# The order of the score, value and side matmuls in a two-stage attention kernel

**Trace summary.** One profiled execution on the slowest core, in us unless ns is written; L12 is line 12 of the kernel. 1 busy time (PEld: TensorE's weight loads), 2 busy tenths in 40 slices (PEclk: granted clock), 3 DMA queues, 4 the chain that ended last, 5 costly groups with the idle time before them and its releaser, 6 DMA issues.

```text
span 949.6 us, 24138 instructions
## 1 busy us (share of the span) xinstructions
PE 837.3 (88%) x9731; PEld 372.2 (39%) x9744; DVE 323.5 (34%) x945; ACT 783.4 (83%) x913; POOL 221.8 (23%) x359
## 2 busy tenths in 40 slices
PE   5689898999999999999999999999999999994261
PEld 2343434344443444343443444443434434443130
DVE  3712625311521006210052332363331553324642
ACT  1477788899999999999999989999989999981540
POOL 3741221111110110000022333132333032331342
PEclk9798999999999999999999999999999999996575
DMA  7975210201020432800100000210001010000101
GB/s 251 267 234 166 90 46 1 90 2 46 15 77 1 102 79 74 239 1 2 46 13 18 2 2 20 56 40 1 3 2 29 4 37 3 1 14 17 39 1 39
DMA packets 34355, 51.58 MB, mean 54 GB/s; under 512 B 4032, under 2 KB 14656, under 8 KB 34240
## 3 DMA queue, kind: packets, MB, share of 16 engines
q1 hardware_dynamic: 32704, 46.30, 17.2%
q0 software_dynamic: 1536, 3.67, 1.3%
HBM read 29.12 MB, written 20.84 MB: 53 GB/s over the span
## 4 chain that ended last, share of the span: by engine, by line
PE 75%; DVE 9%; ACT 8%; issue 4%; DMA 2%; POOL 1%; POOLq 0%; SPq 0%; ACTq 0%; DVEq 0%
PE ps L475 70%; ACT probs L855 6%; PE ps L480 3%; PE ps L730 2%; ACT squares_blockdiag L892 1%; DVE ln_stats L1056 1%; DVE ln_newton L1049 1%; DMA early_late<-in_sin 1%; DMA z_rows<-y_sorted,slot_numbers 1%; POOL z_rows L1006 1%; DVE ln_newton L1051 1%; DVE ln_newton L1050 0%; DMA y_sorted<-early_late 0%; DVE z_rows L1065 0%; DVE squares_blockdiag L1330 0%
## 5 line engine op out<-in xcount | busy, mean ns | idle before, releaser
L855 ACT ACTIVATE probs<-ps 128x1024 f32<-128x1024 f32 (+3 forms) x832 | 740.0, 1008 | 71.7 <-PE ps L475 68.5
L475 PE MATMUL ps<-probs,values 128*9 128x256 f32 (+1 forms) x6528 | 431.8, 378 | 1.9 <-DVE q_rotated L1188 1.6
L475 PE MATMUL ps<-query_rows,key_rows 32*128 32x512 f32 (+3 forms) x1664 | 303.1, 488 | 25.2 <-ACT probs L855 19.8
L475 PEld LDWEIGHTS ps<-probs,values 128*9 128x9 f32 x6528 | 143.8, 91 | 187.1 <-issue 87.4
L475 PEld LDWEIGHTS ps<-query_rows,key_rows 32*128 32x128 f32 x1664 | 127.2, 184 | 223.8 <-ACT probs L855 111.6
L965 POOL TENSOR_SCALAR_AFFINE_SELECT probs<-probs 128x256 f32<-128x256 f32 x128 | 53.8, 421 | 244.6 <-ACT probs L855 240.5
L999 POOL COPY parts<-early_late 128x512 f32 x63 | 37.5, 632 | 142.9 <-PE ps L475 142.9
L1188 DVE COPY q_rotated<-ps 128x512 f32<-128x512 f32 x30 | 20.7, 691 | 136.2 <-PE ps L475 136.2
L978 POOL DMA_INDIRECT z_sorted<-z_rows,slot_numbers x16 | 15.7, 980 | 218.3 <-DVE slot_numbers L1318 214.6
L994 POOL COPY parts<-parts 128x512 f32 x72 | 47.9, 707 | 43.6 <-PE ps L475 38.4
L1200 DVE RECIPROCAL recip<-ps 128x16 f32<-128x16 f32 x32 | 8.2, 257 | 98.7 <-PE ps L480 98.6
(11 more groups left out here) (169 smaller groups left out, 563.2 us busy)
## 6 DMA issues: line engine op xcount, KB each, us to landing
k_scratch<-parts SPq DMA_DIRECT2D x16, 512.0 KB, 3.8
q_scratch<-parts SPq DMA_DIRECT2D x16, 512.0 KB, 5.2
query_rows<-q_scratch SPq DMA_DIRECT2D x32, 256.0 KB, 5.0
key_rows<-k_scratch SPq DMA_DIRECT2D x20, 256.0 KB, 4.8
key_rows<-k_scratch SPq DMA_DIRECT2D x16, 192.0 KB, 4.6
parts<-in_w SPq DMA_DIRECT2D x1, 2048.0 KB, 9.0
early_late<-in_w SPq DMA_DIRECT2D x8, 256.0 KB, 7.2
early_late<-z_sorted SPq DMA_DIRECT2D x4, 384.0 KB, 3.1
```

Of the source, the lines that this page charges most:

```text
L475: return nc.tensor.matmul(out, l, r, start=start, stop=stop, skip_group_check=True)
L855: nc.scalar.activation(Pr[:, t % 2, 2 * p:2 * p + 2, lo:BLK], score_banks(t, p)[:, :, lo:BLK], ACT.Exp, bias=-SHIFT[r["a"]], scale=SCALE). ...
```

**Old kernel.**

| | before |
|---|---|
| median of 3 runs | 954.03 us (952.85 to 955.06) |
| profiled execution, its own time | 951.32 us |
| its span | 949.6 us |
| TensorE matmul (PE) busy | 837.3 us, 88% |
| ScalarE (ACT) busy | 783.4 us, 83% |
| VectorE (DVE) busy | 323.5 us, 34% |
| GpSimd (POOL) busy | 221.8 us, 23% |
| chain of waits | PE 75%, DVE 9%, ACT 8% |

**Reference program.**

```python
# attention 1: causal, with rotated Q and K, over the whole sequence
scores = einsum('bhqd,bhkd->bhqk', rope(x @ wq.T), rope(x @ wk.T)) / sqrt(8)
x = layernorm(x + softmax(where(causal, scores, -inf)) @ (x @ wv.T) @ wo.T)

# feed-forward block: attention 2 (not causal), then one of 8 experts for each row
y = x + softmax(q @ k.T / sqrt(8)) @ v @ w_proj      # q, k, v = ln1(x) @ w_qkv
logits = ln2(y) @ gate_w + gate_b
out = y + (gelu(ln2(y) @ w1[argmax]) @ w2[argmax])
return layernorm(x + out)
```

**Change tried.** The scores of a pair become the unit of the stream. TensorE keeps a list of pairs whose values are still to be multiplied, and after each second pair of scores it multiplies all that are three or more pairs old. Where a side operation or the turning of a run's sums is due in a step, it is issued right behind a single pair of scores, and the count of pairs begins anew behind it; so the values of that place come later, three or more pairs together. `probs` gets six buffers of a pair (three steps) in place of four, and the exponential waits for the values six pairs back. The output projection moves from step 7 to step 6 of a block; the projections of the last block of the first attention move by up to two steps; of the expert rounds, up moves from 50 and 56 to 49 and 55, turn from five steps behind up to four, and down of rounds 3 to 5 from 51, 57 and 63 to 50, 56 and 62. GpSimd's loop over the groups is written out, and a semaphore that nothing waited for goes.

```diff
-UP_AT = (26, 32, 38, 44, 50, 56)
+KEPT = 3
+UP_AT = (26, 32, 38, 44, 49, 55)
+TURN_AT = (30, 36, 42, 48, 53, 59)
+DOWN_AT = (33, 39, 45, 50, 56, 62)
...
-    (13, 14, 16, 18, 20, 22, (25, 26, 29, 30)),
+    (15, 16, 18, 20, 22, 23, (25, 26, 29, 30)),
...
-IN_SHADE = side_order(UP_AT, 5, 7)
+IN_SHADE = side_order(UP_AT, TURN_AT, DOWN_AT)
...
-        Pr = sb("probs", [P, 2, HG, BLK])
+        Pr = sb("probs", [P, KEPT, HG, BLK])
...
-            def scores(step):
+            def scores(step, p):
...
-            def run(r, side, freed, old):
-
-                mine = [run_step(r, n) for n in range(r["k1"] - r["k0"])]
+            late = []
+
+            def late_values(newest):
+
+
+                closed = False
+                while late and 2 * late[0][0]["t"] + late[0][1] <= newest - 3:
+                    step, p = late[0]
+                    if closed and step["start"] and p == 0 and newest <= 2 * step["t"] + 3:
+                        break
+                    values(step, p)
+                    closed = step["stop"] and p == 1
+                    late.pop(0)
+
+            def run(r, side, freed, old, since):
+
                 keys_there(r)
-                for n, step in enumerate(mine):
-                    pos = r["at"] + n
-                    scores(step)
-                    if n == 0 and old:
-                        values(old[-2], 1)
-                        values(old[-1], 0)
-                    elif n == 1 and old:
-                        values(old[-1], 1)
-                    elif n == 2:
-                        values(mine[0], 0)
-                    if n >= 2:
-                        values(mine[n - 2], 1)
-                        values(mine[n - 1], 0)
-                    if n == TURN_STEP and old and old[-1]["r"]["closes"]:
-                        turn(old[-1]["r"], next((c[1:] for c in reversed(freed) if c[0] < pos), None))
-                    if n == TURN_STEP and r["last"]:
-                        general(r["a"], r["qb"], step["t"] + 1)
-                    for f in side.get(pos, ()):
-                        f()
-                return mine
+                for n in range(r["k1"] - r["k0"]):
+                    step, pos = run_step(r, n), r["at"] + n
+                    turning = n == TURN_STEP and old is not None and old["closes"]
+                    due = turning or pos in side
+                    for p in range(2):
+                        scores(step, p)
+                        late.append((step, p))
+                        since += 1
+                        if since == 1 and due:
+                            if turning:
+                                turn(old, next((c[1:] for c in reversed(freed) if c[0] < pos), None))
+                            for f in side.get(pos, ()):
+                                f()
+                            since, due = 0, False
+                        if n == TURN_STEP and r["last"] and p == 1:
+                            late_values(2 * step["t"] + p)
+                            general(r["a"], r["qb"], step["t"] + 1)
+                            since = 0
+                        if since == 2:
+                            late_values(2 * step["t"] + p)
+                            since = 0
+                return since
...
-                todo = {5: [lambda: post_turn(n - 1)], 7: [lambda: post_project(n - 1)]}
+                todo = {5: [lambda: post_turn(n - 1)], 6: [lambda: post_project(n - 1)]}
...
-                    act.wait_ge(pv, 2 * t + p + 5)
+                    act.wait_ge(pv, 2 * (t + LEAD - KEPT) + p + 1)
...
-                    events.append((end + 1, lambda r=r: evac(r)))
+                    events.append((end + 1.5, lambda r=r: evac(r)))
```

More of the change, by code:

```diff
@@ L114, in first_step, with side_order @@
     return runs_in(a, qb)[0]["t0"] if qb < NB else RUNS[-1]["t0"] + S // P if a == 2 else first_step(2, 0)
[L117 to L121, removed]
+def side_order(up, turn, down):
+    ops = [(at, name, r) for name, places in (("up", up), ("turn", turn), ("down", down)) for r, at in enumerate(places)]
     return [(SORTED_AT[n], "sorted", n) for n in range(2)] + sorted(ops)
-IN_SHADE = side_order(UP_AT, 5, 7)
-AT_END = side_order(tuple(30 + 6 * r for r in range(ROUNDS)), 8, 13)
+IN_SHADE = side_order(UP_AT, TURN_AT, DOWN_AT)
+AT_END = side_order(*(range(first, first + 6 * ROUNDS, 6) for first in (30, 38, 43)))
 OPS = len(IN_SHADE)
@@ L287, in build @@
         dch, pch = sem("dve_chain"), sem("pool_chain")
-        S_set, exp, pv, evac_done, recip, pt, normed, cut_done, cut_seen = (
-            sem(n) for n in ("scores", "exp", "values_mm", "sums_taken", "recip", "turned", "normed", "cut", "cut_seen"))
+        S_set, exp, pv, evac_done, recip, pt, normed, cut_done = (
+            sem(n) for n in ("scores", "exp", "values_mm", "sums_taken", "recip", "turned", "normed", "cut"))
         att_set, post_t, post_e, post_p, post_x = (sem(n) for n in ("att_set", "post_t", "post_e", "post_p", "post_x"))
@@ L616, in general @@
                     pe.wait_ge(s["gen_unit"], (qb + 1) * units)
-            def scores(step):
+            def scores(step, p):
                 r, t = step["r"], step["t"]
[L621 to L629, removed]
+                if 2 * t + p:
+                    pe.wait_ge(exp, 2 * t + p)
+                for hh in range(2):
+                    rows = slice((2 * p + hh) * ROWS, (2 * p + hh + 1) * ROWS)
+                    last = mm(score_banks(t, p)[:, hh, step["lo"]:BLK],
+                              KAv[rows, r["g"], step["kt"] * P:(step["kt"] + 1) * P],
+                              QAv[rows, r["qb"] % 2, r["g"], step["lo"]:BLK])
+                last.then_inc(S_set, 1)
             def values(step, p):
@@ L647, in values @@
                         w = vals[:, step["kt"], r["g"] * HG + h, :]
-                        src = Pr[:, t % 2, h, :].rearrange("k (j o q) -> k j o q", o=2, q=P)[:, first:, odd, :]
+                        src = Pr[:, t % KEPT, h, :].rearrange("k (j o q) -> k j o q", o=2, q=P)[:, first:, odd, :]
                         last = mm(sums[at:at + VW, 2 * p * P + first * P:2 * (p + 1) * P], w, src,
@@ L774, in freed_in @@
                     return [(BOUND1_AT, bound_taken, 1), (OK1_AT, flag, 1)]
-                freed = [(7, post_x, n)]
+                freed = [(6, post_x, n)]
                 if a == 2 and qb:
@@ L825, in _ @@
                 pe.wait_ge(A[1][name], NB)
-            mine = None
+            old, since = None, 0
             for a in (1, 2):
@@ L831, in _ @@
                     for r in runs_in(a, qb):
[L832 to L835, removed]
+                        since = run(r, side, freed, old, since)
+                        old = r
+            late_values(2 * (old["t0"] + S // P) + 2)
             turn(RUNS[-1], None)
@@ L851, in exps @@
                 for p in range(2):
-                    act.wait_ge(pv, 2 * t + p + 5)
+                    act.wait_ge(pv, 2 * (t + LEAD - KEPT) + p + 1)
                     act.wait_ge(S_set, 2 * t + p + 1)
-                    nc.scalar.activation(Pr[:, t % 2, 2 * p:2 * p + 2, lo:BLK], score_banks(t, p)[:, :, lo:BLK],
+                    nc.scalar.activation(Pr[:, t % KEPT, 2 * p:2 * p + 2, lo:BLK], score_banks(t, p)[:, :, lo:BLK],
                                          ACT.Exp, bias=-SHIFT[r["a"]], scale=SCALE).then_inc(exp, 1)
@@ L957, in split1, with cut @@
                 nc.gpsimd.tensor_tensor(q3[:, b, 1, :], qa[:, :], q3[:, b, 0, :], ALU.subtract).then_inc(s["q_split"], 1)
-            def cut(t, i):
+            def cut(step):
+                i = step["lo"] // P
                 for p in range(2):
-                    pool.wait_ge(exp, t * 2 + (p + 3))
-                    pool.sem_inc(cut_seen, 1)
-                    at = Pr[:, i % 2, 2 * p:2 * p + 2, i * P:(i + 1) * P]
+                    pool.wait_ge(exp, 2 * step["t"] + p + 3)
+                    at = Pr[:, step["t"] % KEPT, 2 * p:2 * p + 2, i * P:(i + 1) * P]
                     nc.gpsimd.affine_select(out=at, in_=at, compare_op=ALU.is_ge, fill=0.0, base=0,
                                             pattern=[[0, 2], [1, P]], channel_multiplier=-1).then_inc(cut_done, 1)
-            def group(qb, g):
-                for i in range(TB):
-                    cut(g * steps_of(True, qb) + (first_step(1, qb) + qb * TB + i), i)
             def rows_sent(b):
@@ L1020, in _ @@
             for qb in range(NB):
-                with pool.Fori(0, G) as g:
-                    group(qb, g)
+                for r in runs_in(1, qb):
+                    for i in range(TB):
+                        cut(run_step(r, qb * TB + i))
             for b in range(NB):
@@ L1417, in attention @@
                     route(qb - 1)
-                    due(17)
                     if qb >= 2:
```

**Estimate beforehand.** ScalarE and TensorE were taken as nearly in balance, so gain could only come from the 68.5 us of ScalarE idle time ended by TensorE; 9 + 6 + 6 - 6 = 15 us gave 939 us, range 926 to 953.

**Outcome.** Change in run time: +3.0%.

| | before | after |
|---|---|---|
| median | 952.76 us (10 runs) | 980.13 us (9 runs) |
| ratio after / before, 95% interval | | 1.0297 (1.0264 to 1.0331) |
| profiled execution's span | 949.6 us | 982.0 us |

What follows compares the result with a forecast made beforehand.

Steps and rivals of the forecast that it cites:

- the starts of runs: At the start of a run ScalarE idles 0.32 and 0.25 us; shrinking this in some 25 of 34 runs gains 9 us.
- the expert rounds: ScalarE gaps of 0.34 and 0.35 us per round, 12 us over 18 rounds; half counted, a 6 us gain.
- step 51: Where turning and check stood together, the 2.34 us gap should fall to about 0.4 in three blocks, gaining 6 us.
- exposed answers of VectorE: Neighbouring side operations lack values between them to hide VectorE's answer: some ten places at about 0.6 us cost 6 us.
- The other side as the prediction saw it: TensorE waits the full 1.05 us at every such neighbour, run starts gain nothing: about 969 us; slower given 0.15.

**Why the prediction was wrong.**

**The main cause.** Runs of steps are named below by attention (1 or 2), block of queries and group of heads (both from 0): 2.2.1 is the second attention, third block, second group. The forecast was 939 us, faster by 15 us; measured were 980.13 us against 952.76 us. The change moved VectorE's taking of a finished run's sums behind other VectorE work, and TensorE cannot begin the next run's values until it is done, because there is one bank of sums. Two lines do it: the taking is due 1.5 steps behind a run's end, not 1, and the call that carried out what is due at step 17, between the routing and the final layer norm (`due(17)`, not in the diff printed with the change), is gone. TensorE's value matmuls waited 23.5 us for the taking of sums, against 1.6 us before. With both put back and all else as changed, the kernel took 952.62 us, 0.9996 of the time before (0.9977 to 1.0015). The call at 17 accounts for 12.5 us of the loss (965.16 us with only the half step undone), the half step for 15.0 us. Done alone on the kernel before, the half step gave 982.05 us (17.5 also comes too late for the call at 17) and the missing call 966.89 us.

**The step that failed: the sum had no term for it.** The prediction added 9 us for the starts of runs, 6 for the expert rounds and 6 for step 51, and took off 6 for exposed answers of VectorE. So it weighed VectorE only as an engine that answers side operations; it names neither the half step nor the missing call, and put both at nothing without a reason. They cost 27.5 us. VectorE's program is a list of events merged with fixed points at whole steps (10, 11, 13, 17 and so on). An event at 17 is carried out before the fixed work at 17; one at 17.5 after all of it. In run 1.1.2 the work at 17 is the copying and splitting of the projections, and the run went from 13.65 to 22.28 us (14.95 us with the half step alone undone). VectorE's timeline before (start and duration in us):

```profile
109.49 0.69 DVE L1188 COPY q_rotated<-ps 128x512 f32<-128x512 f32 x1 [1.23 <-PE ps L475]
110.50 0.69 DVE L1256 COPY values<-ps 128x512 f32<-128x512 f32 x1 [0.32 <-PE ps L475]
```
and after, with the matmuls that waited:
```profile
114.32 0.69 DVE L1267 COPY values<-ps 128x512 f32<-128x512 f32 x1 [3.23 <-PE ps L476]
...
117.53 0.68 DVE L1199 COPY q_rotated<-ps 128x512 f32<-128x512 f32 x1
...
118.36 2.75 PE L476 MATMUL ps<-probs,values 128*9 128x256 f32 x24 [3.62 <-DVE q_rotated L1199]
```

In 2.2.1 and 2.3.1 the work at 17 is a layer norm. VectorE is busy only 34% of the span, and that share says nothing about this: what counted was what stood ahead of one copy of 0.68 us.

**Why a stall of 5.5 us costs 9 us.** In run 2.2.1 TensorE waited 5.51 us, and the run became 9.3 us longer. The windows of the kernel after the change show the rest (stretch and its length, busy us and instruction count of PE, PEld, DVE, ACT and POOL; then the granted clock of TensorE, the DMA share and GB/s):

```profile
636.00:643.00 7.00, 7.00 (x90) 2.81 (x90) 6.13 (x31) 6.48 (x8) 3.35 (x4) 1.00 0.09 30
643.00:649.00 6.00, 0.62 (x4) 0.19 (x2) 5.96 (x5) 2.81 (x4) 5.04 (x9) 0.69 0.25 77
649.00:654.00 5.00, 4.88 (x38) 1.51 (x38) 0.00 (x0) 1.94 (x2) 0.00 (x0) 0.50 0.20 56
654.00:657.00 3.00, 3.00 (x22) 1.45 (x24) 0.61 (x3) 1.86 (x2) 0.00 (x0) 0.50 0.00 0
657.00:664.00 7.00, 7.00 (x82) 2.54 (x70) 0.00 (x0) 5.73 (x8) 0.00 (x0) 0.87 0.00 0
```

The clock was 1.00 (2.4 GHz) while TensorE worked, fell during the idle stretch, and was 0.50 (1.2 GHz) from 649 to 657 us, with TensorE busy nearly all of that time; sixteen value matmuls took 1.90 us there against 1.05 us at the full clock. By these rows TensorE did in 7.9 busy us at half the clock what takes about 4 us at the full one; 5.5 and 4 us are 9.5 us, an estimate, against the 9.3 us measured. Over all kernels with late sums, this wait was 2.5 to 5.5 us long in 2.2.1 and 2.3.1 and made the run longer by 1.2 to 1.7 times as much. The Trainium skill ("TensorE: Matmul & The Clock Gate", section "What's actually happening") says that a gate gives the array one of two clocks, 1.2 or 2.4 GHz, by how busy it was of late; this trace agrees, with 0.50 behind 5.51 us of idling and 1.00 before it.

**The forecast gain of the stream was not there either.** With VectorE's order put back, what is left of the change is the new stream, and it was forecast to bring 15 us; it brought none within 0.2%.
- The starts of runs were put down for 9 us, 0.36 us in each of 25 runs. The mechanism is right: after the change ScalarE worked through the starts of 2.0.3 (at 445.2 us) and 2.1.0 (at 474.6 us) without a gap,

```profile
415.10 71.79 ACT L869 ACTIVATE probs<-ps 128x1024 f32<-128x1024 f32 x78 [0.17 <-PE ps L476]
```

  and in quiet runs the size is roughly so (2.0.2 went from 29.39 to 29.10 us). But only eleven runs are quiet, 3.7 us in sum by the starts of the exponentials in the profiled executions. Run 2.1.2 became 2.4 us longer.
- The expert rounds and step 51 were put down for 6 us each, because ScalarE idled there. For the expert rounds the prediction saw that TensorE is nearly full and counted half; the runs gave nothing. The two windows below (same columns) are the third and fourth run of the third block of attention 2, first in the kernel before:

```profile
656.70:725.90 69.20, 65.99 (x904) 29.87 (x900) 21.90 (x40) 62.54 (x70) 22.65 (x37) 1.00 0.02 6
```
and in the kernel after the change with VectorE's order put back:
```profile
659.10:728.10 69.00, 65.71 (x910) 29.18 (x902) 21.94 (x39) 62.67 (x71) 23.88 (x38) 1.00 0.03 8
```

  TensorE works 66 of 69 us in both, and in both ScalarE waits about as long for it:

```profile
ACT probs L855 <- PE ps L475: 6.5, 11, 2.3
```
```profile
ACT probs L869 <- PE ps L476: 6.2, 11, 1.5
```

  The gap of step 51, the longest, fell from 2.3 to 1.5 us and not to the forecast 0.4, and the others took up most of the difference. Here the gaps stood behind an engine that was at work, and reordering moved them.
- The cost of side operations with no values between them was put down for 6 us. TensorE's waits for VectorE between 350 and 862 us grew by 13 us, from 6.3 to 19.5 us. What they cost is open as a whole. In run 2.1.2 TensorE waited 3.3 us for VectorE against 0.5 us before, and the run became 2.4 us longer; in 2.2.2, with 0.9 us of such waits, it became 0.2 us shorter. When values were put between the side operations, the waits fell to 11.6 us but the kernel took 973.13 us and not 952.62 us; that edit also parted the pairs of scores, which kept TensorE busy 33 us longer, so it cannot tell the two apart. The prediction has no term for the parting of scores either: a pair alone takes TensorE 0.50 us, as long as two pairs side by side, and the new stream has 149 such pairs where the kernel before has none. With the scores TensorE was busy 303.1 us before and 305.6 us in the new stream, so this price is small in sum there.

**The other side as the prediction saw it** (969 us, all from such exposed waits) had the right direction by luck: with VectorE's order put back, the new stream with its exposed waits took as long as the kernel before, 952.62 us, so the waits are not where the loss came from.

**What to carry to other kernels.**

When a change renumbers an event of an engine that "has time", list what that engine does between the old place and the new one, and who waits for the event; a single buffer behind it (here one bank of sums) makes a late copy of 0.7 us into a stall of the whole pipeline. Price the idle time of a waiting engine by what the engine it waits for does meanwhile: where that one was at work 66 of 69 us here, reordering only moved the gap. A stall that lowers TensorE's clock costs more than its own length, here 1.2 to 1.7 times as much.

**What the runs showed of the hardware.**

VectorE's layer norm was itself stretched while GpSimd copied. Its four TENSOR_SCALAR of 128 x 128 take 1.12 us together when GpSimd is silent, here in the kernel before:

```profile
636.02 1.12 DVE L1065 TENSOR_SCALAR x_rows<-x_rows,ln_meanvar,ln_newton 128x128 f32<-128x128 f32 x4
```

After the change they take 5.36 us in run 2.2.1, from 643.02 us on, where GpSimd makes eight copies one behind the other between 643.55 and 648.04 us. One of the four took 4.05 us, from 643.53 to 647.57 us, through seven copies and into the eighth; the view of the tile shows the spread (duration ns min/median/max):

```profile
L1076 DVE TENSOR_SCALAR x_rows<-x_rows,ln_meanvar,ln_newton x32: 331/346/4047, 98.2 to 979.0; 128x128 f32<-128x128 f32 x32
```

The Trainium skill ("SBUF — State Buffer", section "Who interferes with whom") says that a VectorE tensor_scalar in a two-port mode and a GpSimd instruction cannot use their shared port pair at once, and that the later one waits until the earlier one is done. The trace agrees that VectorE stood still beside a copying GpSimd, 4.05 us against 0.33 us. It does not show the rest of that rule: by the recorded starts VectorE's instruction was 0.02 us ahead of the first copy, and it was held through a whole train of copies, not one. So the sums were late by a layer norm and by GpSimd's staging of weights. That the copies lengthen the layer norm by some 4 us (5.36 less 1.12) is read from these rows; a kernel without them was not run.
